# The front of a four-stage sequence kernel: split first products, transposes that open the branch sums, subjects on GpSimd, style steps on ScalarE, a new product order

## Chip, core and metric

One core of a Trainium2 chip (NeuronCore). The metric is the device time of one execution in microseconds, lower is better. All tensors are float32; the inputs' layout is prepared on the host and doesn't count.

## What is computed

The reference chains four layers on x of 8 samples, 128 tokens, 128 features. Cut to what matters here:

```python
# layer 0: one of three branches per sample, residual, layer norm
out_nr  = gelu(x @ w1_nr + b1_nr) @ w2_nr + b2_nr
out_tsr = gelu(x @ w1_tsr + b1_tsr) @ w2_tsr + b2_tsr
out_sr  = gelu(gelu(x @ w1_sr + b1_sr) @ w2_sr + b2_sr) @ w3_sr + b3_sr
x = layernorm(x + where(c == 0, out_nr, where(c == 1, out_tsr, where(c == 2, out_sr, 0)))) * gamma + beta
# layer 1: norm over features, norm over tokens, style by subject, 8 experts, top 2
h = layernorm(x) * ln_g + ln_b
h_norm = (h - h.mean(1)) * rsqrt(h.var(1) + 1e-8)
hyp = relu(subj_emb[subject_ids] @ hyp_w1 + hyp_b1) @ hyp_w2 + hyp_b2
gamma, beta = split(relu(hyp @ sty_w1 + sty_b1) @ sty_w2 + sty_b2)
h = h_norm * (softplus(gamma) + 1e-8) + beta
combine = top-2 gates of softmax(h @ router_w)
x = x + sum_e combine_e * (relu(h @ exp_w1_e + exp_b1_e) @ exp_w2_e + exp_b2_e)
# layer 2: low-rank adapter per domain, residual, layer norm; layer 3: rotation by two angles
```

## The kernel before

The program is written engine by engine, in one block, with semaphores by hand: each engine runs its own list in order, and a wait at the head of a list holds all that stands behind it. No scheduler moves anything, except that the builder puts the loads of ScalarE's tables and one entry of GpSimd's (shown as ISA in the order below) where it needs them.

The samples go through the front in three groups, `FRONT` = samples 0-1, 2-3, 4-7. For a group f TensorE runs `first(f, n)` for n = 0 to 3 (the two halves of w1_sr, w1_nr, w1_tsr; w_l0 times x, features on partitions), ScalarE the Gelus in `L0_ORDER` (`gelu(f, n)`), and `second(f)` is n = 4, the second layer of the third branch, which reads the Gelus of n = 0 and 1. `L0_BANK` names the PSUM bank of each. `branch_parts` and `branch_rest` then sum, token rows on partitions, x with its bias (as a product of `xb` with the identity) and the three branches, whose second weights were multiplied by the sample's mask (`masked`, w2m). VectorE takes the norm's statistics from that bank (`first_stats`, `first_rows`, `second_rows`), a second norm (`second_stats`, `normed` gives z), and TensorE turns z back to features (`to_features`). `turned_stats`, `style_sums`, `style_factors` make scale and shift per feature and sample, ScalarE applies them (`styled`), and `split_styled` cuts the result into a high and a low part in the one-pass format fp32r (`hsh`, `hsl`). Inverse roots are powers on GpSimd (`inverse_root`, 12 of them, the first operations with arithmetic on that engine).

The style comes from five small products on bank 7, 8 columns wide: one-hot subjects, then `style_product(1)` to `(3)` and `style_last`, each fed by a step of VectorE (`style_step`, line 733). The one-hot is made by `subjects` on VectorE (line 723). Softplus needs Exp and Ln on ScalarE, so its function table is loaded three times in a row (lines 522, 619, 522), and `w1h` of expert 0 (`first_high(0)`) stands between.

The experts follow from line 1325: `hidden(n)` with three one-pass products each (high and low parts), `output(n)` as full float32 products (two instructions each) for early units and in parts later. Most of TensorE's 662 instructions are behind the front. They are the same in both kernels, except that the third group's branch sums and norms run among them.

The lines that the steps below touch:

```python
            for f, n in L0_ORDER[0:10]:
                gelu(f, n)
            bring_in(ACT.Exp)
            first_high(0)
            act.wait_ge(style_pre, 1)
```

```python
                for b in range(lo, hi):
                    g, t = within_half(b, b + 1)
                    M(y_part(b), xb[:, b, :], ident, start=(b == lo), stop=False)
                    pe.wait_ge(w2m_ready, b + 1)
```

## Time and profile before

| what | us |
|---|---|
| median of 3 runs (lowest, highest) | 144.74 (144.38, 144.75) |
| profiled execution | 145.04 |
| its span, first to last instruction | 143.2 |
| TensorE busy | 136.3 |
| ScalarE busy | 97.1 |
| VectorE busy | 92.6 |
| GpSimd busy | 25.9 |

The profile is one execution. Its timeline merges neighbouring instructions of one line: start, duration of the group, engine, line of the program, output<-inputs, how many, and in brackets how long the engine idled before and what ended that. One float32 product of TensorE is two instructions, a transpose or an fp32r product is one. The ends of TensorE's instructions are modelled and overlap the next start, so its pace is read from start to start.

### The profile page before, as it was taken

What the parts mean: (1) busy time and instruction counts of PE and PEld (TensorE: products, weight loads), DVE (VectorE), ACT (ScalarE), POOL (GpSimd) and SP (SyncE); (2) the same over time, 40 slices, a digit from 0 to 9 for tenths busy, and PEclk for the clock granted to TensorE, in tenths of its full rate; (3) what the DMA queues carried; (4) which work ended last, traced back from release to release, by engine and by line L of the source; (5) the groups of instructions that cost most, each with busy time, mean ns of one, the idle gap of its engine ahead of it and who ended that gap; (6) DMA issues with size and microseconds to landing.
All of it is one profiled execution on the core that took longest, in us unless ns stands there. A gap on an engine that the chain in (4) does not pass through costs nothing.

```text
span 143.2 us, 2169 instructions
## 1 busy us (share of the span) xinstructions
PE 136.3 (95%) x662; PEld 104.0 (73%) x662; DVE 92.6 (65%) x313; ACT 97.1 (68%) x180; POOL 25.9 (18%) x38
## 2 busy tenths in 40 slices
PE   6999999999999999999999999999999999999950
PEld 6887736999888666466667877888888588997540
DVE  0197798885997026389867997492675624934673
ACT  3172999971919807857799999999988763555010
POOL 0001111210024105202375021020220002220210
PEclk9999999999999999999999999999999999999995
DMA  4799930000019600340755379934434203360011
GB/s 115 262 382 451 426 159 5 0 0 0 5 39 256 150 1 13 63 73 5 178 191 99 56 216 263 296 85 91 88 82 93 37 0 69 80 149 2 0 37 37
DMA packets 7419, 16.30 MB, mean 114 GB/s; under 512 B 1224, under 2 KB 2400, under 8 KB 7024
## 3 DMA queue, kind: packets, MB, share of 16 engines
q1 hardware_dynamic: 5104, 12.41, 26.3%
q0 software_dynamic: 1872, 3.41, 13.6%
q10 hardware_dynamic: 432, 0.35, 0.8%
q8 instruction: 5, 0.08, 0.2%
q14 instruction: 6, 0.05, 0.1%
HBM read 12.18 MB, written 0.57 MB: 89 GB/s over the span
## 4 chain that ended last, share of the span: by engine, by line
PE 78%; issue 9%; DVE 7%; POOL 3%; ACT 1%; DVEq 0%; POOLq 0%; ACTq 0%
PE bank L1267 12%; PE bank L1241 9%; PE bank L1245 8%; PE bank L1242 8%; PE bank L1130 6%; PE bank L1258 6%; PE bank L1260 5%; PE bank L1259 5%; PE bank L1184 3%; PE bank L1138 3%; POOL n_inv L472 2%; PE bank L1271 2%; PE bank L1279 2%; PE bank L1286 2%; PE bank L1222 1%
## 5 line engine op out<-in xcount | busy, mean ns | idle before, releaser
L596 ACT ACTIVATE w2m<-bank,wsm 128x512 f32<-128x512 f32 (+1 forms) x60 | 35.2, 610 | 10.4 <-PE bank L1245 9.5
L1241 PE MATMUL bank<-hsh,w1h 128*128 128x512 f32 (+1 forms) x80 | 35.1, 438 | 0.3 <-DVE hsh L855 0.3
L1245 PE MATMUL bank<-hsl,w1h 128*128 128x512 f32 (+1 forms) x80 | 28.0, 350 | 0.0
L1242 PE MATMUL bank<-hsh,w1l 128*128 128x512 f32 (+1 forms) x80 | 27.9, 348 | 0.0
L1267 PE MATMUL bank<-w2m,w2raw 128*128 128x256 f32 (+1 forms) x72 | 24.3, 451 | 0.0
L948 DVE TENSOR_TENSOR hidl<-w2m,hidh 128x1024 fp32r<-128x1024 f32 x12 | 14.7, 1223 | 14.3 <-ACT hidh L600 14.3
L600 ACT ACTIVATE hidh<-bank,wsm 128x512 fp32r<-128x512 f32 x32 | 22.2, 694 | 0.0
L472 POOL TENSOR_TENSOR n_inv<-n_v,expo 128x2 f32<-128x2 f32 (+1 forms) x12 | 10.1, 841 | 59.4 <-DVE n_v L779 59.4
L1241 PEld LDWEIGHTS bank<-hsh,w1h 128*128 128x128 f32 x80 | 15.0, 188 | 6.4 <-issue 3.7
L1242 PEld LDWEIGHTS bank<-hsh,w1l 128*128 128x128 f32 x80 | 15.1, 189 | 4.2 <-issue 2.4
L1245 PEld LDWEIGHTS bank<-hsl,w1h 128*128 128x128 f32 x80 | 15.0, 188 | 2.5 <-DVE hsl L857 0.4
L596 ACT ACTIVATE hid_more<-bank,wsm 128x512 f32<-128x512 f32 (+1 forms) x20 | 11.5, 602 | 6.2 <-PE bank L1245 5.5
L1267 PEld LDWEIGHTS bank<-w2m,w2raw 128*128 128x128 f32 x72 | 12.7, 189 | 3.0 <-issue 1.4
L1258 PE MATMUL bank<-hidh,w2h 128*128 128x512 f32 x32 | 12.9, 403 | 0.0
L770 DVE BATCH_NORM_STATS2 n_st<-bank 128x6 f32<-128x128 f32 x24 | 5.6, 287 | 11.1 <-PE bank L1194 7.2
L1260 PE MATMUL bank<-hidl,w2h 128*128 128x512 f32 x32 | 12.6, 394 | 0.0
L1259 PE MATMUL bank<-hidh,w2l 128*128 128x512 f32 x32 | 12.5, 392 | 0.0
L530 ACT ACTIVATE branch<-bank,colt 128x256 f32<-128x256 f32 (+1 forms) x15 | 7.8, 542 | 6.8 <-PE bank L1130 5.7
L483 POOL DMA_DIRECT2D branch<-z x7 | 6.2, 887 | 32.5 <-DVE z L965 28.9
L1130 PE MATMUL bank<-xf,wl 128*128 128x256 f32 (+1 forms) x24 | 8.8, 499 | 0.0
L483 POOL DMA_DIRECT2D branch<-x x6 | 5.3, 876 | 17.8 <-DVE x L965 15.9
L1267 PE MATMUL bank<-hid_more,w2raw 128*128 128x256 f32 (+1 forms) x24 | 8.3, 450 | 0.0
(160 smaller groups left out, 208.9 us busy)
## 6 DMA issues: line engine op xcount, KB each, us to landing
xb<-gates_all SPq DMA_DIRECT2D x7, 256.0 KB, 3.6
cg<-gates_all SPq DMA_DIRECT2D x7, 256.0 KB, 4.2
branch<-z POOLq DMA_DIRECT2D x7, 256.0 KB, 4.4
w1raw<-w SPq DMA_DIRECT2D x1, 1536.0 KB, 11.0
w2raw<-w SPq DMA_DIRECT2D x1, 1536.0 KB, 14.0
branch<-x POOLq DMA_DIRECT2D x6, 256.0 KB, 4.2
rot<-rot_all SPq DMA_DIRECT2D x1, 1536.0 KB, 7.6
w1raw<-w SPq DMA_DIRECT2D x1, 512.0 KB, 6.9
```

Source lines behind the costliest of these rows:

```text
L472: V.tensor_tensor(n.inv[:, lo:hi], n.v[:, lo:hi], expo[:, 0:hi - lo], ALU.pow).then_inc(inv_ready, 1)
L596: ins = A_(chunk(hid, n), src, ACT.Relu, bias=b)
L600: ins = A_(chunk(hidh, n), src, ACT.Relu, bias=b)
L948: V.tensor_tensor(hidl[u % NBUF][:], hid[u % NHID], hidh[u % NBUF][:].bitcast(F32), ALU.subtract).then_inc(hid_lo, 1)
L1130: M(o, wl0[:, n, :], xf[:, cols_of_tokens(*FRONT[f])], start=True, stop=True).then_inc(l0_mm, 1)
L1241: M(o, w1h[w][:, cs], high, start=True, stop=False)
L1242: M(o, w1l[w][:, cs], high, start=False, stop=False)
L1245: M(o, w1h[w][:, cs], low, start=False, stop=True).then_inc(hid_mm, 1)
L1258: M(o, w2h[e % NW][:, cs], chunk(hidh, n), start=first, stop=False)
L1259: M(o, w2l[e % NW][:, cs], chunk(hidh, n), start=False, stop=False)
L1260: M(o, w2h[e % NW][:, cs], chunk(hidl, n), start=False, stop=last).then_inc(hid_used, 1)
L1267: M(o, w2raw[:, e, cs], chunk(hid, n), start=first, stop=last).then_inc(hid_used, 1)
```

## The change

What it does, part by part:

- For samples 4 to 7 the four first products are made in three one-pass products each, of high and low parts of x and w_l0. ScalarE writes the high parts (`wl0h` before the first Gelu, `xfh` after the first style step), VectorE the low parts (`front_low_part`); they lie in `hidh0` and `hidl0`, which are free then.
- `branch_parts` adds x by a transpose (`is_transpose=True`) instead of a product with the identity, for all three groups.
- `subjects` moves from VectorE to GpSimd, ahead of the inverse roots, in five steps, each waiting for the one before.
- The four style steps move from VectorE to ScalarE, between Gelus; `first_high(0)` moves ahead of the last Gelu of group 1 and of the table load.
- TensorE runs two first products of group 1 before `second(0)`, the one-hot product before the branch sums of group 0, `style_last` before those of group 1, two first products of group 2 before `to_features(0)`, and six spare products with the identity on bank 7 before `second(2)`.
- The style arithmetic on VectorE is written with fewer steps; `lng2` is made at the start.

```diff
-L0_ORDER = tuple((f, n) for f in range(len(FRONT)) for n in range(5))
-L0_BANK = (0, 1, 2, 3, 6, 5, 0, 1, 2, 3, 0, 1, 2, 3, 6)
+L0_ORDER = ((0, 0), (0, 1), (0, 2), (0, 3), (1, 0), (1, 1), (0, 4), (1, 2), (1, 3), (1, 4),
+            (2, 0), (2, 1), (2, 2), (2, 3), (2, 4))
+L0_BANK = (0, 1, 2, 3, 5, 0, 6, 1, 2, 3, 0, 1, 2, 3, 6)
...
+            def subjects():
+
+                pool.wait_ge(ld_int, 16)
+                V.tensor_copy(sidf[:], intb[0:S, 1, :]).then_inc(sid_ready, 1)
+                pool.wait_ge(sid_ready, 1)
+                V.tensor_scalar(sid0[:], sidf[:], 0.0, float(S), ALU.is_lt, ALU.mult).then_inc(sid_ready, 1)
+                pool.wait_ge(sid_ready, 2)
+                V.tensor_tensor(sid1[:], sid0[:], sidf[:], ALU.add).then_inc(sid_ready, 1)
+                pool.wait_ge(sid_ready, 3)
+                V.tensor_scalar(sid2[:], sid1[:], 0.0, float(S - 1), ALU.max, ALU.min).then_inc(sid_ready, 1)
+                pool.wait_ge(sid_ready, 4)
+                pool.wait_ge(ld_col, 16)
+                V.tensor_scalar(onehot_s[:], sid2[:], col(C_IOTA, S), None, ALU.is_equal).then_inc(style_v, 1)
+
+            subjects()
             inverse_root(n1, 0, 2)
...
             bring_in(ACT.Gelu)
+            act.wait_ge(ld_wl0a, 16)
+            A_(wl0h, wl0a, ACT.Copy).then_inc(front_hi, 1)
             act.wait_ge(ld_col, 16)
-            for f, n in L0_ORDER[0:10]:
+            for f, n in L0_ORDER[0:7]:
                 gelu(f, n)
+            style_step(1, seT[:], SE, ACT.Copy, None)
+            act.wait_ge(ld_xf[2], 16)
+            A_(xfh, xf[:, half[1]], ACT.Copy).then_inc(front_hi, 1)
+            style_step(2, hyp1[:], SH, ACT.Relu, col(C_HB1))
+            gelu(1, 2)
+            style_step(3, hyp2[:], SH, ACT.Identity, col(C_HB2))
+            gelu(1, 3)
+            style_step(4, sty1[:], SH // 2, ACT.Relu, col(C_SB1, SH // 2))
+            first_high(0)
+            gelu(1, 4)
             bring_in(ACT.Exp)
-            first_high(0)
...
+            def front_low_part(low, raw, h, count):
+
+                dve.wait_ge(front_hi, count)
+                V.tensor_tensor(low, raw, h.bitcast(F32), ALU.subtract).then_inc(front_lo, 1)
...
+                link(V.scalar_tensor_tensor(mulT[:, m], style_g[:, m], col(C_LNG), n3.inv[:, m], ALU.mult, ALU.mult))
+                link(V.tensor_tensor(tmpT[:, m], n3.mv[:, m, 0], mulT[:, m], ALU.mult))
+                V.tensor_tensor(addT[:, m], style_b[:, m], tmpT[:, m], ALU.subtract).then_inc(style_mul, 1)
...
+                if f == 2:
+                    w = slice(n * P, (n + 1) * P)
+                    pe.wait_ge(front_lo, 2)
+                    M(o, wl0h[:, w], xfh, start=True, stop=False)
+                    M(o, wl0l[:, w], xfh, start=False, stop=False)
+                    M(o, wl0h[:, w], xfl, start=False, stop=True).then_inc(l0_mm, 1)
...
-                    M(y_part(b), xb[:, b, :], ident, start=(b == lo), stop=False)
+                    M(y_part(b), xb[:, b, :], ident, start=(b == lo), stop=False, is_transpose=True)
...
+            pe.wait_ge(style_pre, 2)
+            spare_products(SPARE_BANK, 6, ident)
             second(2)
```

The built order of GpSimd at its start; names in brackets are semaphores waited for, `ld_int` that of the integers' load, `var_ready` that of a variance. Before:

```order
L464 MEMSET expo 128x4
L472 ISA
L472 TENSOR_TENSOR n1_inv<-n1_v,expo 128x2 [waits var_ready,expo_set]
L472 TENSOR_TENSOR n2_inv<-n2_v,expo 128x2 [waits var_ready]
```

With the change:

```order
L468 MEMSET expo 128x4
L500 CAST sidf<-intb 32x8 [waits ld_int,expo_set]
L502 ISA
L502 TENSOR_SCALAR sid0<-sidf 32x8 [waits sid_ready]
L504 TENSOR_TENSOR sid1<-sid0,sidf 32x8 [waits sid_ready]
L506 TENSOR_SCALAR sid2<-sid1 32x8 [waits sid_ready]
L509 TENSOR_SCALAR onehot_s<-sid2,colt 32x8 [waits ld_col,sid_ready]
```

The entry ISA, which stood ahead of every wait for data, now stands behind the cast and so behind the wait for `ld_int`; four steps and the first inverse root stand behind it.

TensorE from the second layer of group 0 on (bank 6), before; `style_v` counts the style's inputs, the first is the one-hot:

```order
L1138 MATMUL bank6<-branch2,wl0 128x256 [waits l0_act,ld_wl0b]
L1138 MATMUL bank6<-branch3,wl0 128x256
L1130 MATMUL bank5<-xf,wl0 128x256 [waits ld_xf1]
L1130 MATMUL bank0<-xf,wl0 128x256 [waits l0_act]
L1148 MATMUL bank4<-cst,xb 128x128 [waits l0_act,xb_ready,ld_cst]
L1150 MATMUL bank4<-w2m,branch0 128x128 [waits w2m_ready]
L1151 MATMUL bank4<-w2m,branch1 128x128
L1148 MATMUL bank4<-cst,xb 128x128
L1150 MATMUL bank4<-w2m,branch0 128x128 [waits w2m_ready]
L1151 MATMUL bank4<-w2m,branch1 128x128
L1172 MATMUL bank7<-onehot_s,wsm 64x8 [waits style_v,ld_style]
```

With the change:

```order
L1148 MATMUL bank5<-xf,wl0 128x256 [waits ld_xf1]
L1148 MATMUL bank0<-xf,wl0 128x256 [waits l0_act]
L1156 MATMUL bank6<-branch2,wl0 128x256 [waits l0_act,ld_wl0b]
L1156 MATMUL bank6<-branch3,wl0 128x256
L1188 MATMUL bank7<-onehot_s,wsm 64x8 [waits style_v,ld_style]
L1166 MATMUL bank4<-cst,xb 128x128 [waits l0_act,xb_ready,ld_cst]
L1168 MATMUL bank4<-w2m,branch0 128x128 [waits w2m_ready]
L1169 MATMUL bank4<-w2m,branch1 128x128
L1166 MATMUL bank4<-cst,xb 128x128
L1168 MATMUL bank4<-w2m,branch0 128x128 [waits w2m_ready]
L1169 MATMUL bank4<-w2m,branch1 128x128
L1188 MATMUL bank7<-seT,wsm 128x8 [waits style_v]
```

The product of the one-hot moved from behind the six products of the branch sums to ahead of them; the second of the chain (seT) now stands ahead of the rest of the branch sums.

TensorE from the transposes of z to the first expert product, before:

```order
L1194 MATMUL bank4<-cst,z 128x128 [waits z_ready,ld_xf2]
L1194 MATMUL bank4<-cst,z 128x128
L1130 MATMUL bank0<-xf,wl0 128x512 [waits l0_act]
L1130 MATMUL bank1<-xf,wl0 128x512 [waits l0_act]
L1130 MATMUL bank2<-xf,wl0 128x512 [waits l0_act]
L1130 MATMUL bank3<-xf,wl0 128x512 [waits l0_act]
L1138 MATMUL bank6<-branch2,wl0 128x512 [waits l0_act]
L1138 MATMUL bank6<-branch3,wl0 128x512
L1241 MATMUL bank0<-hsh,w1h0 128x256 [waits hsh_ready,w1_lo,l0_act]
```

With the change (the first two of the four products in parts stand ahead of the transposes):

```order
L1210 MATMUL bank4<-cst,z 128x128 [waits z_ready]
L1210 MATMUL bank4<-cst,z 128x128
L1144 MATMUL bank2<-hidh0 128x512 [waits front_lo,l0_act]
L1145 MATMUL bank2<-hidh0,hidl0 128x512
L1146 MATMUL bank2<-hidl0,hidh0 128x512
L1144 MATMUL bank3<-hidh0 128x512 [waits front_lo,l0_act]
L1145 MATMUL bank3<-hidh0,hidl0 128x512
L1146 MATMUL bank3<-hidl0,hidh0 128x512
L1200 MATMUL bank7<-cst 128x128 [waits style_pre]
L1200 MATMUL bank7<-cst 128x128 x5
L1156 MATMUL bank6<-branch2,wl0 128x512 [waits l0_act]
L1156 MATMUL bank6<-branch3,wl0 128x512
L1257 MATMUL bank0<-hsh,w1h0 128x256 [waits hsh_ready,w1_lo,l0_act]
```

Each product of 128x512 became three, and six spare ones stand ahead of the second layer.

ScalarE between the Gelus of groups 0 and 1, before (Gelus branch1 and branch4 of group 1, the table, w1h):

```order
L530 ACTIVATE branch1<-bank2,colt 128x256 [waits l0_mm]
L530 ACTIVATE branch4<-bank3,colt 128x256 [waits l0_mm]
L522 ACT_TABLE_LOAD
L522 ACTIVATE table_in<-table_in 1x1
L538 ACTIVATE w1h0<-w1raw 128x512 [waits ld_first1]
L617 ACTIVATE gexp<-gabs 128x8 [waits style_pre]
```

With the change:

```order
L549 ACTIVATE branch4<-bank6,colt 128x256 [waits l0_mm]
L557 ACTIVATE seT<-bank7 64x8 [waits style_mm]
L646 ACTIVATE hidh0<-xf 128x512 [waits ld_xf2]
L559 ACTIVATE hyp1<-bank7,colt 128x8 [waits style_mm]
L549 ACTIVATE branch0<-bank1,colt 128x256 [waits l0_mm]
L559 ACTIVATE hyp2<-bank7,colt 128x8 [waits style_mm]
L549 ACTIVATE branch1<-bank2,colt 128x256 [waits l0_mm]
L559 ACTIVATE sty1<-bank7,colt 64x8 [waits style_mm]
L566 ACTIVATE w1h0<-w1raw 128x512 [waits ld_first1]
L549 ACTIVATE branch4<-bank3,colt 128x256 [waits l0_mm]
L541 ACT_TABLE_LOAD
L541 ACTIVATE table_in<-table_in 1x1
L656 ACTIVATE gexp<-gabs 128x8 [waits style_pre]
```

w1h stands ahead of the last Gelu and of the table load, and four style steps and the copy of x among the Gelus.

## Rows read from the trace of the kernel before

**Rows 1.** Page, part 1: busy time, share of the span, instructions.

```profile
PE 136.3 (95%) x662; PEld 104.0 (73%) x662; DVE 92.6 (65%) x313; ACT 97.1 (68%) x180; POOL 25.9 (18%) x38
```

**Rows 2.** TensorE's waits: line, for whom; us in total, times, longest.

```profile
PE bank L1241 <- DVE hsh L855: 0.3, 1, 0.3
PE bank L1194 <- DVE z L813: 0.3, 1, 0.3
```

**Rows 3.** TensorE, timeline of the front: start us, us, what, count.

```profile
1.09 4.21 PE L1184 MATMUL bank<-z 128*128 128x128 f32 x18 [1.09 <-DVE z L693]
5.20 2.83 PE L1130 MATMUL bank<-xf,wl 128*128 128x256 f32 x8
7.86 1.06 PE L1138 MATMUL bank<-branch,wl 128*128 128x256 f32 x4
8.76 1.03 PE L1130 MATMUL bank<-xf,wl 128*128 128x256 f32 x4
9.62 0.39 PE L1148 MATMUL bank<-cst,xb 128*128 128x128 f32 x2
...
17.99 3.60 PE L1130 MATMUL bank<-xf,wl 128*128 128x512 f32 x8
21.64 1.96 PE L1138 MATMUL bank<-branch,wl 128*128 128x512 f32 x4
```

**Rows 4.** TensorE, timeline: expert products of 512 columns, transposes.

```profile
42.32 0.39 PE L1245 MATMUL bank<-hsl,w1h 128*128 128x512 f32 x1
42.55 0.39 PE L1241 MATMUL bank<-hsh,w1h 128*128 128x512 f32 x1
...
52.34 0.60 PE L1194 MATMUL bank<-cst,z 128*128 128x128 f32 x4
...
52.78 0.60 PE L1200 MATMUL bank<-cst,x 128*128 128x128 f32 x4
```

**Rows 5.** ScalarE, timeline of the front.

```profile
14.56 0.47 ACT L530 ACTIVATE branch<-bank,colt 128x256 f32<-128x256 f32 x1 [0.70 <-PE bank L1138]
...
16.46 0.61 ACT L538 ACTIVATE w1h<-w1raw 128x512 fp32r<-128x512 f32 x1
17.11 0.21 ACT L617 ACTIVATE gexp<-gabs 128x8 f32<-128x8 f32 x1
...
20.27 1.23 ACT L530 ACTIVATE branch<-bank,colt 128x512 f32<-128x512 f32 x2
```

**Rows 6.** VectorE, timeline of the front.

```profile
6.64 0.32 DVE L698 TENSOR_SCALAR msk<-intb 128x8 f32<-128x8 int32 x3 [5.61 <-DMA intb<-ints]
...
17.51 0.68 DVE L756 TENSOR_TENSOR w1l<-w1raw,w1h 128x512 fp32r<-128x512 f32 x1
...
22.22 0.29 DVE L855 CAST hsh<-hs 128x256 fp32r<-128x256 f32 x1 [0.31 <-ACT hs L556]
...
31.11 1.02 DVE L720 TENSOR_TENSOR w2m<-wl,msk 128x384 f32<-128x384 f32 x2
```

**Rows 7.** Line 472: instructions, duration ns min/median/max, first and last start.

```profile
L472 POOL TENSOR_TENSOR n_inv<-n_v,expo x12: 696/710/1379, 13.1 to 139.2; 128x2 f32<-128x2 f32 x8, 128x4 f32<-128x4 f32 x4
L472 POOLq MODIFY_POOL_CONFIG  x2: 7/9/11, 0.8 to 0.8; - x2
```

**Rows 8.** GpSimd, timeline: the first inverse root.

```profile
13.14 0.70 POOL L472 TENSOR_TENSOR n_inv<-n_v,expo 128x2 f32<-128x2 f32 x1 [12.30 <-DVE n_v L779]
```

**Rows 9.** Line 491, in the columns of rows 7.

```profile
L491 POOL COPY adapt_one<-wsm x8: 203/204/1288, 68.5 to 74.2; 33x33 f32 x8
```

**Rows 10.** DMA issues: what, count, KB each, us to landing.

```profile
colt<-cols ACTq DMA_DIRECT2D x1, 8.5 KB, 2.9
...
angb<-angles SPq DMA_DIRECT2D x1, 8.0 KB, 13.7
```

**Rows 11.** Stretches: length, busy of PE, PEld, DVE, ACT, POOL; granted clock, DMA, GB/s.

```profile
138.00:139.00 1.00, 0.10 (x1) 0.00 (x0) 0.80 (x5) 0.00 (x0) 0.00 (x0) 1.00 0.39 131
...
140.00:141.00 1.00, 0.00 (x0) 0.00 (x0) 0.91 (x4) 0.00 (x0) 0.00 (x0) 0.53 0.00 0
```

More of the change, by code:

```diff
@@ L163, in build @@
         gpre = sb("gpre", [P, NB])
-        gneg = sb("gneg", [P, NB])
         gmax = sb("gmax", [P, NB])
@@ L176, in build @@
         xb = sb("xb", [P, NB, T])
+        sidf = sb("sidf", [S, NB])
         sid0 = sb("sid0", [S, NB])
@@ L265, in build @@
         gates01 = xb[:].rearrange("p b t -> p (b t)")
+        front_high, front_low = hidh[0], hidl[0]
+        wl0h, wl0l = (t[:, 0:4 * P] for t in (front_high, front_low))
+        xfh, xfl = (t[:, 4 * P:] for t in (front_high, front_low))
+        wl0a = wl0[:, 0:4, :].rearrange("p n d -> p (n d)")
         gs = [slice(g * G, (g + 1) * G) for g in range(NG)]
@@ L295, in build @@
         expo_set = sem("expo_set")
+        sid_ready = sem("sid_ready")
+        front_hi = sem("front_hi")
+        front_lo = sem("front_lo")
         msk_ready = sem("msk_ready")
@@ L531, in gelu, with style_step @@
                    bias=col((C_B1SRA, C_B1SRB, C_B1NR, C_B1TSR, C_B2SR)[n])).then_inc(l0_act, 1)
+            def style_step(n, out_ap, parts, func, bias):
+                in_ap = bank[STYLE_BANK][0:parts, 0:NB]
+                act.wait_ge(style_mm, n)
+                if bias is None:
+                    A_(out_ap, in_ap, func).then_inc(style_v, 1)
+                else:
+                    A_(out_ap, in_ap, func, bias=bias).then_inc(style_v, 1)
             def first_high(e):
@@ L1006, in last_rows @@
                 ins.then_inc(res_ready[lo // G], 1)
+            dve.wait_ge(ld_col, 16)
+            link(V.tensor_tensor(lng2[:], col(C_LNG), col(C_LNG), ALU.mult))
+            front_low_part(wl0l, wl0a, wl0h, 1)
             dve.wait_ge(ld_int, 16)
@@ L1012, in _ @@
             masked(0, 2)
-            subjects()
             biased(2, 4)
-            masked(2, 4)
-            style_step(1, seT[:], SE, None, False)
+            front_low_part(xfl, xf[:, half[1]], xfh, 2)
+            masked(2, 3)
             q0 = first_stats(0)
-            style_step(2, hyp1[:], SH, col(C_HB1), True)
             dve.wait_ge(ld_rows, 16)
             first_rows(0)
-            style_step(3, hyp2[:], SH, col(C_HB2), False)
+            masked(3, 4)
             second_rows(0, q0)
-            style_step(4, sty1[:], SH // 2, col(C_SB1, SH // 2), True)
+            style_rows()
             q0 = second_stats(0)
-            style_rows()
+            style_shifts()
             normed(0, q0)
-            first_low(0)
             q0 = turned_stats(0)
             style_sums()
+            first_low(0)
             style_factors(0, q0)
@@ L1129, in first @@
                 o = l0_bank(f, n)
-                M(o, wl0[:, n, :], xf[:, cols_of_tokens(*FRONT[f])], start=True, stop=True).then_inc(l0_mm, 1)
+                if f == 2:
[4 more added lines that the diff above has]
+                    M(o, wl0h[:, w], xfl, start=False, stop=True).then_inc(l0_mm, 1)
+                else:
+                    M(o, wl0[:, n, :], xf[:, cols_of_tokens(*FRONT[f])], start=True, stop=True).then_inc(l0_mm, 1)
             def second(f):
@@ L1139, in second, with branch_parts @@
                 ins.then_inc(l0_mm, 1)
-            def branch_parts(f, between=lambda: None):
+            def branch_parts(f):
                 lo, hi = FRONT[f]
@@ L1151, in branch_parts @@
                     M(y_part(b), ht[:, g, t], w2m[:, b, 1, :], start=False, stop=False)
-                    if b == lo:
-                        between()
             def branch_rest(f):
@@ L1295, in _ @@
                 first(0, n)
-            pe.wait_ge(ld_wl0b, 16)
-            second(0)
             pe.wait_ge(ld_xf[1], 16)
@@ L1300, in _ @@
             first(1, 1)
+            pe.wait_ge(ld_wl0b, 16)
+            second(0)
+            pe.wait_ge(ld_style, 16)
+            style_product(0)
             pe.wait_ge(ld_cst, 16)
             branch_parts(0)
-            pe.wait_ge(ld_style, 16)
-            style_product(0)
+            style_product(1)
             branch_rest(0)
             first(1, 2)
-            style_product(1)
+            style_product(2)
             first(1, 3)
-            style_product(2)
+            style_product(3)
             second(1)
-            style_product(3)
-            branch_parts(1, style_last)
+            style_last()
+            branch_parts(1)
             branch_rest(1)
-            pe.wait_ge(ld_xf[2], 16)
-            to_features(0)
             first(2, 0)
             first(2, 1)
+            to_features(0)
             first(2, 2)
             first(2, 3)
+            pe.wait_ge(style_pre, 2)
+            spare_products(SPARE_BANK, 6, ident)
             second(2)
```

48 lines of the change are left out of this document (5 added, 43 removed).

## The prediction

> **What bounds the kernel now.** I read the page first, then the waits of TensorE, then the timelines of the front engine by engine, then the queues. TensorE is busy 95% of the span [rows 1], and after its first instruction it waits for another engine twice, 0.3 us each [rows 2]. So the time is TensorE's row of work: what shortens it, or makes it wait, moves the end by as much, and nothing behind the front (up to about 23.6 us) makes up for a shift. Of the front the reader is to see three things. The first four products of tokens 0 to 255 start at 5.20, the second layer at 7.86, two more products at 8.76 and the first branch product at 9.62 [rows 3]. The second layer of samples 4 to 7 starts at 21.64 [rows 3], because ScalarE ends the two Gelus that it reads at 21.50 (20.27 plus 1.23) [rows 5]. And the styled rows come at 22.22 [rows 6], just before TensorE asks for them. The profiled execution took 145.04 us with a span of 143.2; the median of the runs is 144.74, so 0.30 less. I sum against 145.04 and take 0.30 off at the end.
>
> **The change, part by part.**
>
> First products of samples 4 to 7 in parts. Now 8 instructions of 128x512 take 0.43 us each, 17.99 to 21.42 [rows 3]. In their place stand 12 one-pass instructions at the pace of the expert products, 0.23 us (42.32 to 42.55) [rows 4]: 2.77 for 3.43, 0.67 us less. The high parts (two copies of 0.61 us on ScalarE, priced as the one at 16.46 [rows 5]) and the low parts (two subtractions on VectorE, 0.68 each as that of w1l [rows 6]) stand where those engines wait: ScalarE idles 0.70 before 14.56 alone [rows 5], VectorE until 6.64 [rows 6]. They cost nothing while that cover is there; only the low part of x stands late, among the norms, and can hold VectorE up by at most its own length.
>
> Transposes open the branch sums. A product of two instructions takes 0.22 us (9.62 x2) [rows 3], four transposes 0.44 (52.34 to 52.78), so 0.11 each [rows 4]. Eight of them save 0.11 each: 0.45 us in the front, 0.45 in the third group at about 30 us. There the masks of samples 6 and 7 are written from 31.11 for 1.02 us [rows 6], just ahead of the products that read them, and they move up with the front only. So the second 0.45 is between 0 and 0.45; I take 0.2.
>
> Six spare products. Two instructions each at the pace of rows 3: 6 x 0.22 = 1.3 us more work. By count the front's work is then 0.67 + 0.45 - 1.3, 0.2 us longer, and it matters only against ScalarE's chain.
>
> ScalarE's chain. w1h (0.61 from 16.46) stood between the table load and gexp at 17.11 [rows 5]; it now comes before the last Gelu of group 1, where ScalarE waits. So gexp, both further table loads and the two Gelus at 20.27 come 0.65 earlier, and end at 20.85. The style steps put on ScalarE are four of about 0.2 us in the same gaps. TensorE reaches the second layer, after its spare products, at about 20.9, so it starts at 21.0 instead of 21.64: 0.65 us gained, and the spare products cost 0 to 0.2 of it. VectorE keeps up: the shorter style arithmetic (two steps for five behind the transposed statistics) pays for most of what the low part of x delays it.
>
> For samples 4 to 7 one linked step more follows the inverse root; TensorE waits 0.3 us there already [rows 2]. Between 0 and 0.3, I take 0.1.
>
> So without the last part the sum is -0.65 - 0.2 + 0.1 = **-0.75 us**.
>
> Subjects on GpSimd. This is what decides. In the built order the cast waits for ld_int, and the entry ISA stands behind the cast; before, it stood ahead of all waits. In the trace that entry is the pair MODIFY_POOL_CONFIG, 7 to 11 ns each at 0.8 us [rows 7]. Whatever the pair starts, GpSimd then has 12.30 us without work, and its first inverse root begins at 13.14 on time [rows 8]. So its length L is unseen: at least 0, at most 12.3 us. It is now begun when the integers land, 6.64 [rows 6], and four steps queue behind it. A small step costs 0.20 us (the copy of 33x33) to 0.70 (the inverse root) [rows 7, 9]; these are tiny and without a power, so I take the copy, with its hand-over 0.22, five of them 1.1 us. The one-hot is ready at 6.64 + 1.1 + L = 7.75 + L. TensorE asks for it right behind the second layer. That is at 9.6: the same three groups of rows 3 are run, in another order. What waits behind is all of TensorE (the branch products, which do not need it), and behind those ScalarE's seT, the copy of x, VectorE's low part and every norm. Nothing covers it: TensorE stands for L - 1.85.
>
> For L the nearest rows are small loads from HBM, if the pair fetches anything (the trace gives its name and nothing else): 8.5 KB took 2.9 us on empty queues, and 8 KB that were issued last, behind the weights, 13.7 us [rows 10]. The pair begins at 6.8, so it meets that stream of weights. I take the middle, **8.3 us**, and a stop of **6.45 us**; the ends are 0 and 12.3.
>
> The GPSIMD Engine Reference of the Trainium skill, section 2.1 (Instruction dispatch), says that ModifyPoolConfig brings code into the cores' instruction memory, and that the first call to a freshly loaded kernel pays about 6 us (5.95 measured) that no instruction of the profile shows. This trace agrees as far as it can: nothing shows, and 5.95 fits in the 12.30. By that figure the stop would be an estimated 4.1 us and the time 150.2.
>
> The clock. TensorE ends at 138.1; its granted clock is still 1.00 in 138 to 139 and 0.53 in 140 to 141 [rows 11], so it fell to its lower level (1.2 of 2.4 GHz) after some 2 us in which TensorE did nothing, and this stop is longer. At the lower level the 18 opening instructions of 128x128 took 0.234 us each (4.21 / 18) where 0.11 is the pace later, and the next eight took 2.66 us (5.20 to 7.86) where four behind them take 0.90 [rows 3]: 2.2 and 0.9, so up to 3.1 us lost in a whole warm-up. Between 0 and 3.1; TensorE now hands work to and fro with ScalarE in that stretch, which hides some. I take **2.2 us**.
>
> **Sum.** 145.04 - 0.75 + 6.45 + 2.2 = 152.94 for a profiled execution, less 0.30: **152.6 us**.
>
> **The rivals.**
> *The pair costs next to nothing (faster).* Place: the GpSimd queue at 6.8 us. It decides below L = 1.85, and up to 2.6 there is still a gain. For it: its own records last 18 ns, the first inverse root was not late by anything one can see. Against: nobody needed GpSimd for 12 us, so an on-time root proves little. Then the time is 145.04 - 0.75 - 0.30 = **144.0**.
> *A short load or slow steps.* Five steps at the 0.70 of an inverse root, with L near 0, put the one-hot at 10.3: a stop of 0.7 us, too short for the clock, **144.7**: no change. For it: only one arithmetic form of GpSimd is in the trace. Against: the copy takes 0.20.
> *Half a load.* L of 3 to 5 us: a stop of 1.2 to 3.2, the clock down or not: 145 to 149, say **147.0**.
> *Transposes or parts don't save what I say.* Either alone gives back at most 0.45 or 0.67 us, and the first only where ScalarE is not the bound. It shifts every case by less than 0.5 and needs no case of its own.
>
> **How the numbers follow.** My forecast 0.58; nothing visible 0.27; slow steps 0.08; half a load 0.07. A measurement of this kernel tells 0.3% (0.43 us) from no change, so faster is 0.27, the same 0.08, slower 0.65. The likeliest case's own range is 149 to 157 (L from 5.5 with little lost to the clock, to 11 with all of it). The range has to reach to the fast case: 143.8 to 155.0. Left out are about one in six of the forecast's cases above it (0.10) and one in four of the fast ones below it (0.07).
>
> **What would show it.** In the profile after: the two MODIFY_POOL_CONFIG records at about 6.8 us, and sid0 several us behind the cast; the one-hot product of TensorE (first row of style_product) not at 9.6 but at about 16, with an idle time before it put down to GpSimd; instructions of 128x128 at 0.2 us behind it for some us, and a granted clock below 1. The chain of waits must pass through GpSimd between 7 and 16. If the stop is there, the distance from that product to the first expert product should still be about 11.4 us plus the clock's share (9.6 to 21.0 plus 1.8). The forecast is wrong if sid0 follows the cast within half a microsecond: then read the first Gelu of samples 4 to 7 at 19.6 and the second layer at 21.0 to see the -0.65, and the four first products in 2.8 us.

## Result and the profile after

| | us |
|---|---|
| kernel before, median of 10 runs (lowest, highest) | 144.75 (144.38, 145.11) |
| changed kernel, median of 10 runs (lowest, highest) | 143.69 (143.47, 144.7) |
| ratio, 95% interval | 0.9938 (0.9919 to 0.9957) |
| changed kernel, profiled execution and its span | 143.54, 141.7 |

The change makes the kernel 0.6% faster. The forecast was 152.6 us: wrong by 8.9 us and in its sign. What happened is the first rival ("the pair costs next to nothing"), 0.3 us under its 144.0. All ratios leave out executions more than 1.5% above their kernel's fastest, which are two of the four of experiment 3, the profiled one among them.

GpSimd decides it. Its timeline after the change:

```profile
6.89 0.18 POOL L500 CAST sidf<-intb 32x8 f32<-32x8 int32 x1 [6.06 <-DMA intb<-ints]
7.17 0.27 POOL L502 TENSOR_SCALAR sid<-sidf 32x8 f32<-32x8 f32 x1
7.52 0.19 POOL L504 TENSOR_TENSOR sid<-sid,sidf 32x8 f32<-32x8 f32 x1
7.80 0.25 POOL L506 TENSOR_SCALAR sid<-sid 32x8 f32<-32x8 f32 x1
8.15 0.37 POOL L509 TENSOR_SCALAR onehot_s<-sid,colt 32x8 f32<-32x8 f32 x1
```

and the pair of line 502 (duration ns min/median/max, first and last start):

```profile
L502 POOLq MODIFY_POOL_CONFIG  x2: 1/1/1, 7.0 to 7.1; - x2
```

The pair of MODIFY_POOL_CONFIG stands where the forecast put it, behind the cast, at 7.0 and 7.1. The cast ends at 7.07 (6.89 plus 0.18), and sid0 starts at 7.17: 0.10 us for the pair and the hand-over, against the 8.3 us taken for L. The three hand-overs behind it, with no pair between, take 0.08 to 0.10 too (7.44 to 7.52, 7.71 to 7.80, 8.05 to 8.15), so next to nothing is left for the pair. The one-hot is ready at 8.52.

TensorE's timeline of the front, the counterpart of [rows 3]:

```profile
5.09 2.86 PE L1148 MATMUL bank<-xf,wl 128*128 128x256 f32 x12
7.79 1.03 PE L1156 MATMUL bank<-branch,wl 128*128 128x256 f32 x4
8.74 0.28 PE L1188 MATMUL bank<-onehot_s,wsm 32*64 32x8 f32 x2
...
15.74 0.48 PE L1144 MATMUL bank<-hidh 128*128 128x512 f32 x1
16.06 0.40 PE L1145 MATMUL bank<-hidh,hidl 128*128 128x512 f32 x1
16.29 0.39 PE L1146 MATMUL bank<-hidl,hidh 128*128 128x512 f32 x1
...
18.82 1.50 PE L1200 MATMUL bank<-cst 128*128 128x128 f32 x12
20.18 1.95 PE L1156 MATMUL bank<-branch,wl 128*128 128x512 f32 x4
```

The one-hot product starts at 8.74. The second layer of group 0 began at 7.79, and its four instructions are 0.22 apart, up to about 8.65; the one-hot was there, and TensorE doesn't stop. The products in parts start 0.23 us apart, as priced. The second layer of samples 4 to 7 is at 20.18 for 21.64.

The page's part 1 and TensorE's waits, for [rows 1] and [rows 2]:

```profile
PE 135.0 (95%) x670; PEld 104.5 (74%) x670; DVE 91.2 (64%) x295; ACT 98.7 (70%) x186; POOL 26.7 (19%) x43
```

```profile
PE bank L1200 <- DVE z L732: 1.1, 1, 1.1
PE bank L1257 <- DVE hsh L865: 0.4, 1, 0.4
```

The first of the waits is the start of the program. Where z was waited for, nothing is; the wait for hsh in the third group is 0.1 us longer. ScalarE, for [rows 5]:

```profile
12.89 0.62 ACT L566 ACTIVATE w1h<-w1raw 128x512 fp32r<-128x512 f32 x1
...
15.67 0.19 ACT L656 ACTIVATE gexp<-gabs 128x8 f32<-128x8 f32 x1
...
18.80 1.23 ACT L549 ACTIVATE branch<-bank,colt 128x512 f32<-128x512 f32 x2
```

w1h is done at 13.51, ahead of the table, gexp starts 1.4 us earlier than before (0.9 of it is the earlier start of all, below), and the Gelus of samples 4 to 7 end at 20.03 (18.80 plus 1.23), just ahead of the second layer.

**Where the 1.5 us between the two spans come from.** Three stretches, cut at the second layers of group 0 and of group 2:

- From the second layer of group 0 to that of samples 4 to 7: 13.78 us before (7.86 to 21.64), of which 0.86 are four instructions that now stand ahead of it (8.76 to 9.62) [rows 3]; so 12.92, and 12.39 now (7.79 to 20.18). **0.53 us.**
- Up to the second layer of group 0: before, 5.20 to 7.86 for eight instructions, and 0.86 for the four more; now twelve from 5.09 to 7.79. 3.52 for 2.70, and the start 0.11 earlier: **0.93 us.** Nothing in the change makes these instructions cheaper. The stretch in the two profiles, before and after (columns: length, busy and count of PE, clock, DMA share, GB/s):

```profile
4.00:8.00 4.00, 4.00 (x16) 1.00 0.83 284
```

```profile
4.00:8.00 4.00, 4.00 (x20) 1.00 0.79 284
```

  Before, the instructions up to about 7.0 us started 0.43 apart, the half pace; after the change 0.22 from 5.4 on. The column shows 1.00 in both and misleads: the trace's record of the clock has its first entry at 6.95 us before and at 5.16 after the change, each for full speed, and the view counts the time ahead of it, for which there is no entry, as 1.00. The pace changes where that entry stands. It is the clock, at its lower level until then (1.2 of 2.4 GHz), which rose 1.8 us later in one execution. Among the other profiled executions it rises early and late behind the same opening work (below), so most of the 0.93 is chance of the execution and not a gain.
- Behind the second layer of samples 4 to 7: 121.56 before (143.2 less 21.64), 121.52 now. Nothing.

The medians differ by 1.06 us, and by 0.81 when the change was run again (144.62 to 143.81, experiment 8): more than 0.53 and less than 1.5. The fastest executions, 144.2 of the kernel before in all batches and 143.46 of the change, are 0.74 apart. So 0.2 to 0.5 us of gain is not placed by these stretches. Both profiled executions in the order before (this one and that of experiment 5) had a late clock and were slower than their median, and none shows what that order does with an early one; this stays open.

### The profile page after: what moved, and what is told of

It is laid out like the page before. It is cut to its first block, busy times and chain, and to the rows that moved or that the text cites. A ratio compares the mean times of both kernels' runs of the same rounds, so it can differ in the third digit from the quotient of the medians.

```text
span 141.7 us, 2179 instructions
## 1 busy us (share of the span) xinstructions
PE 135.0 (95%) x670; PEld 104.5 (74%) x670; DVE 91.2 (64%) x295; ACT 98.7 (70%) x186; POOL 26.7 (19%) x43
## 4 chain that ended last, share of the span: by engine, by line
PE 76%; issue 9%; DVE 7%; POOL 4%; ACT 1%; DVEq 0%; POOLq 0%; ACTq 0%
PE bank L1283 11%; PE bank L1257 9%; PE bank L1261 8%; PE bank L1258 8%; PE bank L1274 6%; PE bank L1275 5%; PE bank L1276 5%; PE bank L1200 4%; POOL n_inv L476 3%; PE bank L1156 3%; PE bank L1148 2%; PE bank L1287 2%; PE bank L1295 2%; PE bank L1302 2%; PE bank L1177 1%
## 5 line engine op out<-in xcount | busy, mean ns | idle before, releaser
L975 DVE SCALAR_TENSOR_TENSOR z<-bank,wsm,xb 128x512 f32<-128x512 f32 (+1 forms) x9 | 6.2, 686 | 3.0 <-PE bank L1283 3.0
```

## The experiments

They ran in four batches, each on one chip and beside the kernel before, which took 144.58 (experiments 1 to 4), 144.54 (5, 6 and the first of 7), 144.62 (8) and 144.48 us (the other two of 7). The change itself stood in the third of them alone (143.81); elsewhere "the change" is the 143.69 us above, of another batch. Two theories of the missing stop: **A**, the pair loads nothing that takes time, wherever it stands; **B**, what it starts runs for microseconds, but was begun or done ahead of the cast, in the 6 us in which GpSimd waits for the integers.

**1. An operation of that kind at the start of GpSimd's list.**

```diff
             pool.wait_ge(expo_set, 1)
+            V.tensor_scalar(early_op[:], expo[0:S, :], 0.0, float(S), ALU.is_lt, ALU.mult)
```

> The changed kernel with one small GpSimd operation (an is_lt and mult on 32x4) right behind its first memset, so the pair MODIFY_POOL_CONFIG runs at 0.8 us and is needed at once. Theory A, the pair costs nothing at any time: the operation starts within 0.3 us of the pair, at about 0.9 to 1.1 us, and the time is that of the change, 143.4 to 144.1 us. Theory B, something is brought in behind the scenes from the start of the kernel and was simply done before 7 us in the changed kernel: the operation starts some us late, between 3 and 7 us, and the pair's real length can be read; the time stays that of the change as long as it ends before 6.8.

143.55 us (143.37 to 144.0), ratio 0.9934 (0.9911 to 0.9957). GpSimd:

```profile
0.73 0.10 POOL L469 MEMSET expo<- 128x4 f32 x1 [0.29 <-POOLq L1472]
0.93 0.26 POOL L471 TENSOR_SCALAR early_op<-expo 32x4 f32<-32x4 f32 x1
```

```profile
L471 POOLq MODIFY_POOL_CONFIG  x2: 1/1/1, 0.8 to 0.8; - x2
```

The memset ends at 0.83, the operation behind the pair starts at 0.93, in the first microsecond of the program. Nothing was there to run ahead. A holds, B falls, for a TENSOR_SCALAR, the operation behind the pair here and in the change; what may have been brought in before the program's first instruction is not excluded.

The trace of the kernel before says the same. Packets of kind "instruction" have queues of their own there; the first line is of the whole span, the other two are all queues of its first 20 us (packets, MB, share):

```profile
q14 instruction: 6, 0.05, 0.1%
```

```profile
q1 hardware_dynamic: 1862, 6.07, 79.7%
q10 hardware_dynamic: 432, 0.35, 5.4%
```

The first packet of that kind comes at 20.7 us before and at 19.4 with the change. Neither pair, at 0.8 or at 7 us, was followed by one.

**2. Subjects on VectorE again**, behind the masks of samples 0 and 1; all else as in the change.

```diff
             masked(0, 2)
+            subjects()
             biased(2, 4)
```

> The changed kernel with the four subject steps back on VectorE, behind the first two masks. They took 0.8 us there (9.12 to 9.92 before). The one-hot is then ready at about 10.0 us instead of 8.5, and TensorE asks for it at 8.7 to 9.6: a stop of 0.4 to 1.2 us at the first style product. Theory A (GpSimd's part is what makes the early style product possible): slower than the change by 0.4 to 1.2 us, so 144.1 to 144.9. Rival: the stop is absorbed by ScalarE's chain of tables, as TensorE waits for that anyway and the six spare products can't shrink: then TensorE's whole row shifts all the same, since the tables start behind the Gelus that TensorE feeds; a time equal to the change's, 143.4 to 143.9, would speak for slack that I don't see.

145.32 us (145.14 to 147.09), ratio 1.0086 (1.0044 to 1.0128). TensorE and the stretches around (columns as above):

```profile
10.32 0.25 PE L1183 MATMUL bank<-onehot_s,wsm 32*64 32x8 f32 x2 [1.46 <-DVE onehot_s L754]
```

```profile
12.00:16.00 4.00, 4.00 (x16) 0.57 1.02 433
```

The one-hot comes 1.5 us after TensorE asks for it. Four of the six runs took 145.14 to 145.40, 1.6 us over the change: the stop. Two took 146.81 and 147.09, 3.1 and 3.4 over it, and the profiled one is the first of these: in 12 to 16 the granted clock is 0.57, the lower level for most of the stretch. The other has no profile; its mean clock of 0.985 is under that of the four (0.988 to 0.997), which fits. So the same stop was followed by the lower clock in some executions and cost some 1.5 us more there. More than expected, and it shows what the move of the subjects is for: the new order asks for the one-hot at 8.7, and on VectorE, behind the masks, it is ready at 10.2. Subjects ahead of the masks were not run.

**3. The stop of the forecast, made by hand.** An operation of 8.01 us (powers of ones, 128x48, read by nobody) on GpSimd between the cast and sid0, so L is 8.

```diff
                 pool.wait_ge(sid_ready, 1)
+                V.tensor_tensor(busy_out[:], busy_in[:], busy_in[:], ALU.pow)
                 V.tensor_scalar(sid0[:], sidf[:], 0.0, float(S), ALU.is_lt, ALU.mult).then_inc(sid_ready, 1)
```

> The changed kernel with one inverse power on 128x48 on GpSimd between the cast and the first step, by the price of the inverse roots (0.70 us for 2 columns, 1.03 for 4) about 8.3 us: the length that I had given the pair. The stop of TensorE at the first style product should be 8.3 less the slack of 0.2 to 1.1 us, about 7.5 us. Theory A (my price of the stop, with a clock that falls): the granted clock falls and 2.2 us more are lost, 143.7 + 7.5 + 2.2 = 153.4, 152 to 155 us. Rival (a stop of this length doesn't bring the clock down): 151.2, 150.5 to 151.8.

156.47 us (154.48 to 157.85), ratio 1.0718 (1.068 to 1.0756).

```profile
17.04 0.34 PE L1191 MATMUL bank<-onehot_s,wsm 32*64 32x8 f32 x2 [7.56 <-POOL onehot_s L512]
...
29.61 0.68 PE L1147 MATMUL bank<-hidh 128*128 128x512 f32 x1
```

```profile
24.00:30.00 6.00, 6.00 (x23) 0.50 0.00 0
30.00:40.00 10.00, 10.00 (x62) 1.00 0.01 3
```

TensorE stands 7.56 us; by the record the clock falls at 12.98, during the stop, and TensorE then works at 0.50 until 30.05. From the one-hot product to the first product in parts it needs 12.57 us (17.04 to 29.61), where the change needs 7.00 (8.74 to 15.74): 5.6 us for the clock. That is one execution, of 157.52 us. The other three took 154.48, 155.42 and 157.85 with the same edit; if their stop was the same, the clock cost an estimated 2.5, 3.5 and 5.9 us there (5.6 less or plus the difference of the times), and the mean clocks of the first two, 0.958 and 0.950 against 0.936, say the same: a shorter stretch at the lower level. The forecast's picture of a stop was right, its price of the clock was low: 2.2 taken, at most 3.1.

**4. w1h back behind the table load.**

```diff
-            first_high(0)
             gelu(1, 4)
             bring_in(ACT.Exp)
+            first_high(0)
```

> The changed kernel with the high part of w1 of expert 0 back behind the table load, as it was. Theory A (the front's length is set by ScalarE's chain of tables): the first Gelu of samples 4 to 7 comes 0.65 us later, TensorE stands before the second layer behind the spare products, 0.4 to 0.65 us slower than the change, 144.1 to 144.4. Rival (TensorE's own row sets it): same as the change within 0.1 us.

144.44 us (144.03 to 144.66), ratio 0.9986 (0.9966 to 1.0006): 0.63 to 0.75 over the change.

```profile
15.65 0.62 ACT L566 ACTIVATE w1h<-w1raw 128x512 fp32r<-128x512 f32 x1
16.17 0.19 ACT L656 ACTIVATE gexp<-gabs 128x8 f32<-128x8 f32 x1
```

```profile
20.68 1.96 PE L1156 MATMUL bank<-branch,wl 128*128 128x512 f32 x4 [0.38 <-ACT branch L549]
```

From the second layer of group 0 (7.76) to that of samples 4 to 7 it is 12.92, 0.53 more than in the change and what it was before, and TensorE waits for the Gelus.

**5. The same edit alone, in the kernel before**: `first_high(0)` ahead of the last Gelu of group 1 and of the table load.

> The kernel before with one edit of the change alone: first_high(0) (w1h, 0.63 us of ScalarE) moved ahead of gelu(1,4) and the table load of Exp. In the prediction this move carries the whole front term of -0.65 us. The run with only this move undone was 0.75 us above the change. Theory: 0.4 to 0.8 us shorter than the kernel before, 143.8 to 144.2 us on this chip if the kernel before takes 144.6. Rival (in the order before, gelu(1,4) is pushed back by w1h and holds up its style step, so that the move gains only together with the others): within 0.3 us of the kernel before.

144.65 us (144.18 to 145.03), ratio 0.9999 (0.9983 to 1.0016). Nothing. ScalarE and VectorE:

```profile
13.73 0.62 ACT L538 ACTIVATE w1h<-w1raw 128x512 fp32r<-128x512 f32 x1
...
17.10 0.21 ACT L618 ACTIVATE gexp<-gabs 128x8 f32<-128x8 f32 x1 [0.58 <-DVE gabs L752]
```

```profile
16.90 0.17 DVE L752 TENSOR_TENSOR gabs<-gpre,gneg 128x8 f32<-128x8 f32 x1
```

and VectorE in the profile before:

```profile
16.92 0.17 DVE L751 TENSOR_TENSOR gabs<-gpre,gneg 128x8 f32<-128x8 f32 x1
```

w1h has gone ahead, and gexp starts at 17.10, where it stood (17.11 [rows 5]): it waits for gabs, which VectorE ends at 17.07. Before, two things ended at the same moment, w1h at 17.07 [rows 5] and gabs at 17.09, and the prediction looked at the one on ScalarE alone. In the change gabs comes 2.3 us earlier (VectorE):

```profile
14.57 0.17 DVE L766 SCALAR_TENSOR_TENSOR gabs<-gpre 128x8 f32<-128x8 f32 x1
```

The last products of `style_last` start at 13.91 for 15.78: of these 1.87 us 0.93 is the earlier start of all, and the other 0.94 is TensorE's order and the steps that feed it. From there to the end of gabs it is 0.83 us for 1.31, as the arithmetic is shorter and little stands between. Only with an earlier gabs can the move of w1h bring the table loads forward; no run changes the order or the arithmetic alone.

**6. TensorE's own parts**, each undone alone in the change: the transposes as plain products (`is_transpose=True` taken out), and the first products of samples 4 to 7 in full float32 (`if f == 2:` made false; the parts are still written, and nobody reads them).

> The change with the transposes that open the branch sums issued as plain products with the identity (the is_transpose flag gone, everything else the same). Plain float32 products of 128 columns take about 0.22 us of TensorE each against 0.11 us for a transpose in the trace of the change; 8 of them, of which the third group's 2 to 4 lie ahead of the products that second(2) waits for. Theory (-0.2 us for the third group's transposes, as in the prediction): 0.1 to 0.5 us longer than the change, 143.7 to 144.1 us. Rival (the sums are waited for by VectorE's chain anyway and only TensorE's slack is used): within 0.15 us of the change.

> The change with the third group's first products in full float32 again (four passes) in place of three products of parts; ScalarE and VectorE still make the parts, which nothing reads. A product of parts of 512 columns takes 0.23 us, twelve of them 2.8 us before second(2) at 20.18; in full float32 the same stretch takes four passes for three, some 0.9 us more for the third group. Theory (second(2) is bound by the Gelus of the third group's first products, so that TensorE's work ahead of them counts in full): 0.6 to 1.0 us longer than the change, 144.3 to 144.7 us. Rival (z's chain, ready at 20.0, sets second(2), and the spare products cover the rest): within 0.3 us of the change.

Without transposes 144.15 us (143.87 to 144.82), ratio 0.9975 (0.9956 to 0.9993); without parts 144.79 (144.1 to 145.1), ratio 1.0 (0.9979 to 1.0022). The second layers of the two, first without transposes, then without parts:

```profile
7.46 1.03 PE L1156 MATMUL bank<-branch,wl 128*128 128x256 f32 x4
...
19.16 1.50 PE L1200 MATMUL bank<-cst 128*128 128x128 f32 x12
20.49 1.88 PE L1156 MATMUL bank<-branch,wl 128*128 128x512 f32 x4
```

```profile
8.39 1.03 PE L1156 MATMUL bank<-branch,wl 128*128 128x256 f32 x4
...
21.42 1.88 PE L1156 MATMUL bank<-branch,wl 128*128 128x512 f32 x4
```

From second layer to second layer it is 13.03 us in both (20.49 less 7.46, 21.42 less 8.39), 0.64 more than in the change. The Gelus of samples 4 to 7 end at 20.08 and 20.64 in these two, 0.4 and 0.8 us ahead of the second layer: it is TensorE, with the spare products at the end of its row, that comes late. In the change the two arrive together (the spare products at about 20.15, the Gelus at 20.03), so there every piece of TensorE's work counts too. That holds with the spare products in the row. Without them (experiment 7) TensorE stands 1.21 us at this place, and by count neither the transposes nor the parts would be missed there; no run takes out both.

**7. Without the six spare products**, twice, and once more in the version of experiment 8.

```diff
-            spare_products(SPARE_BANK, 6, ident)
             second(2)
```

> The change without the twelve spare products ahead of second(2) (they take 1.50 us at 18.82 in the profile of the change, and second(2) starts at 20.18, just behind them). Theory 1 (z's transposes and the Gelus of the third group set second(2), the spare products only fill a wait): second(2) still starts at 20.1 to 20.3 after an idle stretch of TensorE of about 1.1 us, and the granted clock falls behind it: if so 0.5 to 2 us longer than the change, 144.1 to 145.6 us. Theory 2 (the spare products themselves hold up second(2)): second(2) starts at 19.5 to 19.9 and the time is 143.0 to 143.4 us. If the clock doesn't mind the stop, no change: 143.5 to 143.8 us.

> The change without the twelve spare products, a second time (the first gave 144.36 us, 143.22 to 144.83, and its profile the same distances as the change). If the spare products protect the clock in a part of the executions: again 144.2 to 144.5 in the median, 0.4 to 0.7 us above the change. If they do nothing and the first median was chance of the clock's start: 143.5 to 143.9.

> The version with both edits (142.65 us) without the spare products. If they protect the clock: 143.0 to 143.4. If they do nothing: 142.5 to 142.8.

144.36 us (143.22 to 144.83), ratio 0.997 (0.9946 to 0.9995); again 144.34 (143.64 to 144.72), ratio 0.9985 (0.997 to 1.0); in the best version 143.21 (143.06 to 143.45), ratio 0.9901 (0.9886 to 0.9917). Three times some 0.6 us over its partner, which ran in another batch each time. In the second of them:

```profile
7.80 1.03 PE L1156 MATMUL bank<-branch,wl 128*128 128x256 f32 x4
...
20.26 1.96 PE L1156 MATMUL bank<-branch,wl 128*128 128x512 f32 x4 [1.21 <-ACT branch L549]
```

TensorE stands 1.21 us, yet the second layer of samples 4 to 7 is 12.46 us behind that of group 0 (12.39 in the change), what follows takes 121.5 us as there, and the granted clock stays 1.00. That execution took 143.64 us, the fastest of its eleven. In the other two executions, of 144.64 and 143.45 us, the second layer of group 0 stands at 8.78 and 8.60, for 7.79 and 7.96 in their partners. From there to that of samples 4 to 7 it is 12.40 in both, and what follows takes 121.6 and 120.6, for 121.5 and 120.6. So nothing behind the second layer of group 0 is slower than in the partners by more than 0.1 us; the difference lies ahead of it, before any of the removed products, where the clock or the data come late (the start of the clock, below). The medians differ, but that the spare products do this is not shown: they fill a wait, and neither a gain from them nor a clock that they save is seen in any profile.

**8. Two improvements that the profile after points to.** TensorE's branch products of samples 4 to 7, and VectorE ahead of them:

```profile
30.05 0.27 PE L1166 MATMUL bank<-cst,xb 128*128 128x128 f32 x1
30.39 0.49 PE L1168 MATMUL bank<-w2m,branch 128*128 128x128 f32 x2
30.72 0.39 PE L1169 MATMUL bank<-w2m,branch 128*128 128x128 f32 x2
```

```profile
29.26 0.22 DVE L857 SCALAR_TENSOR_TENSOR mulT<-style_g,colt,n_inv 128x2 f32<-128x2 f32 x1 [0.81 <-POOL n_inv L476]
...
29.79 1.02 DVE L759 TENSOR_TENSOR w2m<-wl,msk 128x384 f32<-128x384 f32 x2
```

VectorE stands 0.81 us for the inverse root, and then writes the mask that TensorE waits for: 30.05 to 30.39 to 30.72 for what takes 0.11 and 0.22 elsewhere. And hsh is waited for 0.41 us at 57.01, at the end of a chain that starts with the transposes of z at 50.89; TensorE again:

```profile
50.89 0.60 PE L1210 MATMUL bank<-cst,z 128*128 128x128 f32 x4
...
57.01 0.47 PE L1257 MATMUL bank<-hsh,w1h 128*128 128x512 f32 x1 [0.41 <-DVE hsh L865]
57.32 0.40 PE L1258 MATMUL bank<-hsh,w1l 128*128 128x512 f32 x1
```

```diff
             q1 = turned_stats(1)
+            masked(6, 7)
             style_factors(1, q1)
-            masked(6, 8)
+            masked(7, 8)
...
-                if n == 24:
+                if n == 23:
                     to_features(2)
```

The change again, each edit alone, and both:

> The changed kernel itself again, beside the three below on one chip: 143.5 to 143.9 us. In its executions the low pace of the first products should end early in some and late in others, so that runs lie between 143.4 and 144.7.

> The change with the mask of sample 6 (0.51 us of VectorE) moved ahead of the style factors of group 1, where VectorE stands 0.81 us for the inverse root of GpSimd. In the change TensorE's branch product of sample 6 starts at 30.39 where its pace has it at 30.16. Theory: that 0.23 us goes, and nothing else moves: 0.2 us less than the change. Rival (the root comes before the mask is done, and the style factors come 0.2 us later, which the styled rows hide): the same 0.2. If the later mask of sample 7 becomes the wait instead: no change.

> The change with the transposes of samples 4 to 7 one unit earlier (behind unit 23 in place of 24), so that the chain from them to hsh (transposes 50.89, hsh 56.43, TensorE waits 0.41 us at 57.01) begins about 1.5 us earlier; z is ready at 46.9. Theory: the wait of 0.41 goes: 0.4 us less than the change, 143.2 to 143.3. Rival (the chain then stands in ScalarE's and VectorE's way and other units come late): no change or slower by up to 0.3.

> Both edits: 0.6 us less than the change if they add, 143.0 to 143.1 us; TensorE then has no wait on another engine behind the front.

| | median (lowest, highest) | ratio to before, interval | from second layer of samples 4 to 7 to the end |
|---|---|---|---|
| the change again | 143.81 (143.46, 144.37) | 0.9945 (0.9926, 0.9965) | 142.0 - 20.46 = 121.5 |
| mask in the gap | 143.71 (143.03, 144.28) | 0.9935 (0.9911, 0.9959) | 141.9 - 20.68 = 121.2 |
| transposes earlier | 143.14 (142.96, 143.19) | 0.9893 (0.9875, 0.991) | 141.4 - 20.46 = 120.9 |
| both | **142.65** (142.6, 142.8) | 0.9861 (0.9845, 0.9878) | 141.0 - 20.35 = 120.7 |

The waits of TensorE with both edits, and its branch products of sample 6:

```profile
PE bank L1201 <- DVE z L732: 1.1, 1, 1.1
```

```profile
30.33 0.39 PE L1169 MATMUL bank<-w2m,branch 128*128 128x128 f32 x2
30.55 0.39 PE L1170 MATMUL bank<-w2m,branch 128*128 128x128 f32 x2
```

Both waits are gone, and in the trace the gains add up: 0.3, 0.6, and 0.9 together (121.55, 121.22, 120.92 and 120.64 unrounded). By the medians the transposes gain 0.67 and both together 1.16; the mask alone gains 0.1, which is not clear of noise. Each is more than the wait itself, since the first products behind a wait also start further apart (30.39 to 30.72 where the pace is 0.22; 57.01 to 57.32 where it is 0.23). The best version is 1.4% under the kernel before and 0.8% under the change (142.65 to 143.81).

**The start of the clock.** In the profiled executions of the kernels that run twelve first products ahead of it, the second layer of group 0 began between 7.46 and 8.78 us. Of the two that run eight, it began at 7.86 and 7.87, which with the other four (0.86) is 8.7. Two things differ: when the first of these products starts (4.79 to 5.50 us; some of the later ones wait for x's DMA), and how long the 0.43 us pace lasts. The first entry of the clock's record gives the latter: 5.16 in the change and 4.06 in its repeat, 4.15 to 6.92 in the other twelve kernels with its order, 6.95 and 7.21 in the two without, TensorE having worked since 1.09 in all. Whether the change itself brings the clock up earlier can't be told from so few.

## Why the prediction was wrong, step by step

**The failed step is L.** The prediction took 8.3 us, the middle of what two small DMA loads took to land [rows 10], for a pair whose records last some 10 ns [rows 7]. Measured: 0.1 us, at 7 us and at 0.8 us; sid0 follows the cast at once, which the prediction itself had named as the sign of being wrong. Its own argument held that "an on-time root proves little", and so gave the loads (0.58 and 0.07) more weight than "its own records last 18 ns" (0.27). There was no row in which anything waited for such a load; the DMA rows were near in kind only if the pair fetched something, which was itself the question. And a view of the kernel before could have answered it: no packet of kind "instruction" in the first 20 us, with the pair at 0.8 (experiment 1). The sentence on the GPSIMD Engine Reference of the Trainium skill (section 2.1, Instruction dispatch), some 6 us for the first call to freshly loaded code, put the same weight on the scale; in this program neither of the two places of the pair shows it. (The time worked out by it adds up to 150.3, not 150.2.)

**The stop and the clock** went with it: without L no stop of 6.45 us. The formula L less 1.85 was about right: with L of 8.01 (experiment 3) it gives a stop of 6.2, and 7.56 was measured. Of the 1.4 between them, 0.70 is the cast (at 7.34, not 6.64), 0.44 the five steps (1.54 us beside the 8.01, not 1.1) and about 0.3 TensorE, which asked at about 9.3, not 9.6. In the change the cast began at 6.89 and the one-hot was ready 1.63 us later: steps of 0.18 to 0.37, and up to 0.1 between two of them. TensorE asked at about 8.65, so little more than 0.1 us was to spare. The clock's 2.2 us would have been 5.6 in one execution and an estimated 2.5 to 5.9 in the others.

**The front, -0.65 us**: 0.53 by the distance of the second layers, so the size is near. The reason given was too short. It credited the whole to w1h on ScalarE; alone that is worth nothing (experiment 5), because the style's gabs was due at the same time. It takes w1h ahead of the table and an earlier gabs together. That TensorE, with its spare products, would arrive just with the Gelus (20.9 and 20.85 in the prediction) was right (20.15 and 20.03). So with the spare products in the row the parts and the transposes are needed too: undo w1h's move, the parts or the transposes alone and 0.53 to 0.64 are lost.

**Transposes of the third group, -0.2, and the linked step, +0.1.** From the first of the third group's transposes to the start of `branch_rest` it is 2.56 us (28.94 to 31.50) for 2.67 before (30.38 to 33.05): 0.1 gained and the rest of the 0.45 held up by the mask of sample 6, as the prediction feared of the masks [rows 6]. The linked step is the 0.1 us more of the wait for hsh. Behind the front nothing was gained or lost in all (121.56 and 121.52 us).

**The ranges.** The stated range, 143.8 to 155.0, missed 143.69 by 0.1 us: the fast case was priced at 144.0 from one profiled execution of the kernel before and set out with a bound only 0.2 us under it, less than the runs of one kernel differ among themselves (143.47 to 144.7 after the change).

## What to carry to other kernels

An instruction whose records last nanoseconds is priced at nanoseconds until a row shows somebody waiting for what it starts; a pause in which nothing waits is no evidence of a load, and whether anything was fetched can be read from the queues. Before crediting a gain to one moved instruction, look at what else its successor waits for and when that is ready: gexp had two things ahead of it that ended within 0.1 us of each other, and moving one of them alone gained nothing. Where two kernels' times differ by as little as here, look in which stretch of the profiles they do: the 0.6 us of experiment 7 stand ahead of the products that were taken out. And where TensorE is the bound, a wait costs more than its length, 0.33 for 0.23 and 0.6 for 0.41 here, so short ones behind the front are worth a one-line edit.

## What the hardware showed unexpectedly

- MODIFY_POOL_CONFIG ahead of the first arithmetic of GpSimd: 0.1 us from the operation before to the one behind it, hand-over included, at 7 us and in the program's first microsecond, and no packet of kind "instruction" up to 19 us.
- TensorE's clock at the start: though TensorE works from 1.09 us on, it rises at 4.1 to 7.2 us, by the execution, and until then instructions of 256 columns are 0.43 us apart. The clock column reads 1.00 there, as the record has no entry yet. Together with the start of the first products it moves the second layer of group 0 by up to 1.3 us, so comparisons of this size need the stretches behind it; medians of ten runs left 0.6 us that no stretch explains (experiment 7).
- After a stop of 7.56 us the granted clock stayed at 0.50 for 13 us of TensorE's work (17.04 to 30.05) and cost 5.6 us on top of the stop, less in two other executions; after one of 1.46 us it fell in the profiled execution, and by their times in two of six.
